# Row sums with held pieces in the order of x, a last search tile scanned in full, and a bias moved to VectorE

## The chip, the cores and the metric

The kernel runs on one core of a Trainium2 chip. The metric is the device time of one execution in microseconds (us). The engines are TensorE (PE, with its weight loads shown as PEld), VectorE (DVE), ScalarE (ACT), GpSimd (POOL) and SyncE (SP, which here only issues DMAs).

## The reference, cut to what matters

`x` is 4096 x 128 and `adj` is 4096 x 4096 (64 MB in float32), with non-negative entries. Four graph layers follow each other, each with a residual and a layer norm:

```
x = layernorm(x + L0(x, adj)); x = layernorm(x + L1(x, adj)); x = layernorm(x + L2(x, adj)); x = layernorm(x + L3(x, adj))

L0: d  = 1/sqrt(rowsum(A));  z = leaky_relu(d * (A @ (d * x)) @ W1 + b1)
    d2 = pairwise squared distances of z;  S = exp(-sqrt(d2)/2), only the 4 nearest of each row kept
    A2 = S + A;  d' = 1/sqrt(rowsum(A2));  out = d' * (A2 @ (d' * x)) @ W2 + b2
L1, L2, L3: three more layers with four more products by A (two, one, one)
```

A product by A needs the scaled `d * x` of all rows, and `d` of a row needs the sum of that whole row of A.

## The kernel before

A is cut into 4 panels of 1024 output rows, and each panel into 16 pieces of 256 input rows (1 MB each, laid out transposed, so that a piece is 128 partitions x 2 x 1024). SP loads pieces into a ring `raw` of 8 buffers, in an order written out by hand; it waits for `raw_free` to say that a buffer is released (L355), and its queue is in order. A piece can be multiplied "whole" (8 float32 matmuls off `raw`) or "split": ACT copies it, rounded, to one of 4 buffers `high` (L474 or L465), DVE forms `low = raw - high` in place (L725 or L730), and PE runs 12 matmuls (high by both parts of x, low by one).

The stages, in order:

- **SUMS** (row sums): pieces `(p, summed_piece(p, t))`, n = 16 p + t, are loaded; DVE adds each to `a_sum[p % 2]` (`add_piece`, L710 to L719). When the 16 pieces of a panel are in, PE sums `a_sum` down the partitions (`read_sums`, L1280, 32 small matmuls at L1134), and `finish(SUMS, p, .)` makes d on ACT and DVE, scales the panel of x (L787, L735, L737), and moves it to its place (ACT's DMA at L490). Step 3 makes a diagonal of d (DVE, L791), from which PE makes `d_bc` (step 4, L1217).
- **SMOOTH** (A @ (d * x)): a piece that arrives for the sums is multiplied as well, if the x that it needs can be there: `EARLY`, 36 pieces, all whole (`product_early`, L1179, matmuls at L1194). The other 28 (`LATE`) are loaded a second time and multiplied afterwards, 5 of them whole (`WHOLE_LATE`) and 23 split (L1203, L1208). The end of each SMOOTH panel (`finish(SMOOTH, p, .)`, steps 1 to 11 on the three engines) is spread over them by `LATE_ENDS`.
- **Search**: 32 tiles of 128 rows. PE makes 4096 scores per row, ACT evicts them (L672), SP stores them to DRAM (L362), DVE reduces them to the maxima of 64 chunks (L1062), finds the 4 best chunks and their indices (`pick_chunks`, L1065, L1067), POOL gathers those chunks back from DRAM (`fetch_chunks`, L410), and DVE finds the 4 best of 256 candidates (`find`, L1080, L1082). `find` lags `pick_chunks` by two tiles; the last two finds come at the end.
- **NEAR** ends each group of 8 tiles (`finish(NEAR, p, .)`: distances, weights, indices `near_i`, the scaled x, rows stored to DRAM at L536).
- **KNN**, GCN1, GCN2, HYPER, NORMED: five full products by A. In KNN, POOL gathers the 4 nearest rows of each row (L433, 32 gathers per panel), then adds the bias b02 to the residual `xr` (L439); DVE weighs the rows (L867, L869); PE adds them to the product (L1141), and multiplies by W2 (`knn_rows`, L1122). DVE then scales (L881), adds `xr` (L882) and normalises (L743 to L757), and the new x goes by DMA (L490) and by `rest_of_x` (L735, L737) to the next stage. The end of panel p runs inside panel p+1 of the same stage, at hand-chosen pieces; in KNN pieces 0 to 8 are whole and 9 to 15 split. In the first panel of KNN pieces 0 to 5 are whole, and ACT has all of `finish(NEAR, 3, .)` in its queue ahead of the copy for piece 6.

## Time and profile before

| | us |
|---|---|
| median of 3 runs | 1661.75 (1661.54 to 1663.21) |
| the profiled execution | 1663.2 |
| its span, first to last instruction | 1661.4 |
| PE busy | 1519.6 (91%) |
| DVE / ACT / POOL busy | 1201.6 / 738.7 / 314.5 |
| mean granted TensorE clock | 0.978 |

The span is the time between the first and the last instruction of the profiled execution. A share of busy time is an average over stages that have different limits, so each part of the change has to be read in its own stage: SUMS and SMOOTH up to 372 us, the search to 614 us, KNN to about 873 us.

### The profile page before, as it was taken

The numbers are of one execution on the slowest core, as the hardware profiler recorded it, in microseconds if no ns is written. First come the engines' busy times: TensorE is split into PE (matmuls) and PEld (weight loads), VectorE is DVE, ScalarE is ACT, GpSimd is POOL, SyncE is SP. The second block draws the span as 40 slices with busy tenths as digits, with TensorE's granted clock in tenths as the row PEclk, the third lists the DMA queues.
The fourth block names the chain that finished last, engine by engine and source line by source line (L and its number), as shares of the span: only waits on it lengthen the run. The fifth ranks groups of instructions, "written<-read, shape, count | busy, mean of one in ns | idle before, by whom it ended". The sixth has DMA issues, their size and how long they took to land.

```text
span 1661.4 us, 17906 instructions
## 1 busy us (share of the span) xinstructions
PE 1519.6 (91%) x5984; PEld 1081.6 (65%) x5984; DVE 1201.6 (72%) x1513; ACT 738.7 (44%) x562; POOL 314.5 (19%) x334
## 2 busy tenths in 40 slices
PE   0388989979999998899999999999999999999997
PEld 0244445758888875466576888877777677767785
DVE  6777636655888987276587777678867788687776
ACT  0000005535565555033235666666656575454443
POOL 0000000003566654788740000000000000000000
PEclk9979989999999999999999999999999999999998
DMA  9959666755878879989888997999979899789992
GB/s 384 410 229 380 244 237 252 303 203 231 316 295 334 343 298 364 345 330 357 344 324 341 370 365 266 366 356 384 375 271 350 341 350 358 271 332 360 354 381 89
DMA packets 84834, 531.78 MB, mean 320 GB/s; under 512 B 12592, under 2 KB 17712, under 8 KB 30000
## 3 DMA queue, kind: packets, MB, share of 16 engines
q1 hardware_dynamic: 61632, 482.37, 74.8%
q10 hardware_dynamic: 14960, 36.18, 5.7%
q0 software_dynamic: 8192, 12.60, 2.4%
q8 instruction: 26, 0.43, 0.1%
q14 instruction: 24, 0.20, 0.0%
HBM read 440.93 MB, written 77.59 MB: 312 GB/s over the span
## 4 chain that ended last, share of the span: by engine, by line
PE 46%; DVE 7%; issue 5%; POOL 2%; ACT 1%; DMA 0%; ACTq 0%; DVEq 0%
PE ps L1169 21%; PE ps L1175 11%; PE ps L1160 10%; DVE low L730 2%; POOL gathered L433 2%; PE ps L1122 2%; ACT high L465 1%; PE ps L1141 1%; DVE t L757 1%; DVE stats L743 1%; PE ps L1127 0%; PE ps L1116 0%; PE ps L1260 0%; DMA gathered<-scaled_rows,near_i 0%; DVE mv L744 0%
## 5 line engine op out<-in xcount | busy, mean ns | idle before, releaser
L730 DVE TENSOR_TENSOR low<-raw,high 128x2048 fp32r<-128x2048 f32 x225 | 505.4, 2289 | 146.0 <-ACT high L465 143.5
L465 ACT ACTIVATE high<-raw 128x2048 fp32r<-128x2048 f32 x225 | 422.6, 1909 | 126.3 <-PE ps L1175 58.0
L1169 PE MATMUL ps<-high,xh 128*128 128x512 f32 x964 | 309.7, 403 | 13.8 <-ACT high L465 11.4
L1169 PE MATMUL ps<-high,xl 128*128 128x512 f32 x964 | 298.2, 391 | 0.0
L1160 PE MATMUL ps<-raw,xh 128*128 128x512 f32 x632 | 277.4, 593 | 1.1 <-ACT scores L672 1.1
L1175 PE MATMUL ps<-low,xh 128*128 128x512 f32 x964 | 259.0, 390 | 5.6 <-DVE low L730 5.6
L1169 PEld LDWEIGHTS ps<-high,xh 128*128 128x128 f32 x964 | 179.3, 189 | 63.4 <-ACT high L465 14.7
L1175 PEld LDWEIGHTS ps<-low,xh 128*128 128x128 f32 x964 | 180.4, 188 | 46.8 <-DVE low L730 9.4
L1160 PEld LDWEIGHTS ps<-raw,xh 128*128 128x128 f32 x632 | 119.3, 190 | 138.1 <-issue 134.7
L1169 PEld LDWEIGHTS ps<-high,xl 128*128 128x128 f32 x964 | 181.5, 188 | 38.4
L1194 PE MATMUL ps<-raw,xh 128*128 128x512 f32 x328 | 154.1, 631 | 30.1 <-issue 15.6
L672 ACT ACTIVATE scores<-ps 128x1024 f32<-128x1024 f32 x128 | 131.2, 1026 | 105.3 <-PE ps L1330 100.2
L433 POOL DMA_INDIRECT gathered<-scaled_rows,near_i x128 | 160.6, 1255 | 55.8 <-issue 55.7
L1062 DVE TENSOR_REDUCE chunk_max<-scores 128x64 f32<-128x4096 f32 x32 | 141.4, 4419 | 40.1 <-ACT scores L672 39.7
L718 DVE TENSOR_TENSOR a_sum<-a_sum,raw 128x2048 f32<-128x2048 f32 x60 | 137.5, 2292 | 36.7 <-DMA raw<-at 34.8
L1194 PEld LDWEIGHTS ps<-raw,xh 128*128 128x128 f32 x328 | 66.0, 204 | 115.2 <-issue 104.4
L410 POOL DMA_INDIRECT t<-score_rows,chunk_row x128 | 121.5, 949 | 64.5 <-issue 46.2
L1325 PE MATMUL ps<-xh,z_tile_h 128*128 128x512 f32 x256 | 102.0, 398 | 4.8 <-DVE h_rows L813 4.8
L1327 PE MATMUL ps<-xh,z_tile_l 128*128 128x512 f32 x256 | 101.8, 398 | 0.0
L1326 PE MATMUL ps<-xl,z_tile_h 128*128 128x512 f32 x256 | 101.6, 397 | 0.0
L1330 PE MATMUL ps<-h_rows,ones_r 128*128 128x512 f32 x256 | 101.5, 396 | 0.0
L493 ACT ACTIVATE t<-ps 128x1024 f32 (+1 forms) x16 | 16.4, 1027 | 165.3 <-PE ps L1141 132.1
(181 smaller groups left out, 1223.6 us busy)
## 6 DMA issues: line engine op xcount, KB each, us to landing
raw<-at SPq DMA_DIRECT2D x396, 1024.0 KB, 6.1
score_rows<-scores SPq DMA_DIRECT2D x32, 2048.0 KB, 6.8
xh<-t ACTq DMA_DIRECT2D x24, 512.0 KB, 6.2
xr<-x_in ACTq DMA_DIRECT2D x12, 512.0 KB, 8.8
x_after<-t ACTq DMA_DIRECT2D x12, 512.0 KB, 7.0
xr<-x_after ACTq DMA_DIRECT2D x12, 512.0 KB, 6.6
t<-score_rows,chunk_row POOLq DMA_INDIRECT x128, 5.8
scaled_rows<-t ACTq DMA_DIRECT2D x4, 512.0 KB, 8.7
```

The costliest lines, as they stand in the source:

```text
L410: pool.indirect_dma_start(out=cands[:, at_buffer, n * CHUNK:(n + 1) * CHUNK], out_offset=None, in_=score_rows[tile][:, :], in_offset=bass. ...
L433: pool.indirect_dma_start(out=gathered[:, k, n, :], out_offset=None, in_=scaled_rows[:, :], in_offset=bass.IndirectOffsetOnAxis(ap=near_i[ ...
L465: act.activation(high[:, q % HI], raw[:, slot_of(s, q)], ACT.Copy).then_inc(hi_ready, 1)
L672: act.activation(scores[tile % 2][:, pair * PW:(pair + 1) * PW], ps[:, pair * PW:(pair + 1) * PW], ACT.Copy).then_inc(flag("scores_out"), 1)
L718: ins = TT(a_sum[:, p % 2], a_sum[:, p % 2], raw[:, q % RAW], ALU.add)
L730: TT(low[:, slot], raw[:, slot], high[:, q % HI].bitcast(F32), ALU.subtract).then_inc(lo_ready, 1)
L1062: dve.tensor_reduce(out=chunk_max[:, i, :], in_=scores[i][:, :].rearrange("p (c d) -> p c d", d=CHUNK), op=ALU.max, axis=AX.X).then_inc(fl ...
L1160: last = mm(acc(p, i * BANK, BANK), xf[b][:, at_tile + j, :], chunk(raw[:, slot, j], i), start=(q, j) == (0, 0), stop=False)
L1169: mm(acc(p, i * BANK, BANK), x_part[:, at_tile + j, :], chunk(high[:, q % HI, j], i), start=(q, j) == (0, 0) and x_part is xh[b], stop=False)
L1175: last = mm(acc(p, i * BANK, BANK), xh[b][:, at_tile + j, :], chunk(low[:, slot, j], i), start=False, stop=(q, j) == (PIECES - 1, JT - 1) ...
L1194: last = mm(acc(p, i * BANK, BANK, SMOOTH), xf[BUF[SMOOTH]][:, JT * q + j, :], chunk(raw[:, n % RAW, j], i), start=(q, j) == (0, 0), stop= ...
L1325: mm(dst, z_tile_h[k % 2][:, :], chunk(zh, i), start=True, stop=False)
```

## The change

Four edits. First, in SUMS the pieces of a panel are summed in another order, and the last four of panels 1 to 3 (`held`) are loaded not to the ring but to the four `high` buffers, which nothing else uses then. Their products are taken later (`products_held`, called before piece 4 of panel 2, before piece 6 of panel 3, and before late piece 4), so that PE does not meet them straight after `read_sums`. SP waits for `held_free` before it loads a held buffer again. `read_sums(3)` comes before piece 9 of panel 3. DVE does the steps 0 and 2 of a panel's end after two adds of the next panel, and step 3 after the third. The late pieces have another order, 7 of 28 are whole, and the steps of SMOOTH's ends lie elsewhere. Second, the last of the 32 search tiles is not stored or gathered: DVE takes the top 8 and their indices from all 4096 scores (`find_in_row`). Third, the bias of KNN is added by DVE, after its wait for `knn_rows`, and no more by POOL. Fourth, the eight parts of `normalise` all count on `y_up`, without a wait for seven of them.

```diff
+SUM_ORDER = ((4, 5, 6, 7, 8, 9, 10, 11, 12, 13, 14, 15, 0, 1, 2, 3), (8, 9, 10, 11, 12, 0, 1, 2, 3, 13, 14, 15, 4, 5, 6, 7),
+             (0, 1, 2, 3, 12, 13, 14, 15, 4, 5, 6, 7, 8, 9, 10, 11), tuple(range(PIECES)))
+
+
 def summed_piece(p, t):
 
-    return (t + PER_X * (p + 1)) % PIECES
-
-
-
-
-EARLY = [(p * PIECES + t, p, summed_piece(p, t)) for p in range(1, PANELS)
-         for t in range(PIECES - PER_X * (p + 1), PIECES)]
-LATE = [(2, q) for q in range(12, 16)] + [(1, q) for q in range(8, 16)] + [(0, q) for q in range(16)]
+    return SUM_ORDER[p][t]
+
+
+
+
+EARLY = [(p * PIECES + t, p, summed_piece(p, t)) for p in range(1, PANELS) for t in range(PIECES)
+         if summed_piece(p, t) < PER_X * (p + 1)]
+LATE = [(1, q) for q in range(8, 12)] + [(2, q) for q in range(12, 16)] + [(1, q) for q in range(12, 16)] + \
+    [(0, q) for q in range(16)]
 SUMMED = PANELS * PIECES
 SMOOTHED = EARLY + [(SUMMED + i, p, q) for i, (p, q) in enumerate(LATE)]
 STREAMED_AS = {n: m for m, (n, _, _) in enumerate(SMOOTHED)}
-DONE_AT = {p: 1 + max(n for n, a, _ in SMOOTHED if a == p) for p in range(PANELS)}
+LAST_OF = {p: max(n for n, a, _ in SMOOTHED if a == p) for p in range(PANELS)}
 assert sorted((p, q) for _, p, q in SMOOTHED) == [(p, q) for p in range(PANELS) for q in range(PIECES)]
 assert len(EARLY) % HI == 0
 
+HELD_AT = PIECES - PER_X
+
+
+def held(n):
+
+    return PIECES <= n < SUMMED and n % PIECES >= HELD_AT
+
+
+
+
+RING_AT = {n: i for i, n in enumerate([n for n in range(SUMMED) if not held(n)] +
+                                      [SUMMED + i for i in range(len(LATE))])}
+HELD_BEFORE = {2: 4, 3: 6}
+SUMS_BEFORE = {3: 9}
+LAST_HELD_BEFORE = 4
+
 LATE_ENDS = [[] for _ in LATE]
-LATE_ENDS[0] = [(SUMS, 3, 4)]
-for i, (p, step) in enumerate((p, step) for p in (3, 2, 1) for step in range(PIECES)):
-    LATE_ENDS[1 + i // 2].append((SMOOTH, p, step))
-
-WHOLE_LATE = (0, 1, 8, 15, 22)
+LATE_ENDS[LAST_HELD_BEFORE] = [(SUMS, 3, 4)]
+for p, at_piece in ((3, 5), (2, 11), (1, 17)):
+    for i, steps in enumerate(((1,), (3,), (5,), (6, 7), (8, 9), (10, 11))):
+        LATE_ENDS[at_piece + i] += [(SMOOTH, p, step) for step in steps]
+
+WHOLE_LATE = (0, 1, 2, 3, 10, 16, 22)
...
+        raw_held = at_byte("raw_held", [HI, JT, PW], F32, high_at)
...
+        def buffer(n):
+
+            return raw_held[:, n % PIECES - HELD_AT] if held(n) else raw[:, RING_AT[n] % RAW]
+
+        def wait_loaded(eng, n):
+
+            if held(n):
+                eng.wait_ge(held_in[n % PIECES - HELD_AT], 16 * (n // PIECES))
+            else:
+                eng.wait_ge(loaded[RING_AT[n] % RAW], 16 * (RING_AT[n] // RAW + 1))
+
+        def released(n):
+
+            return RAW + RING_AT[n] + 1
...
+                if held(n):
+                    if p > 1:
+                        sp.wait_ge(held_free, PER_X * (p - 2) + n % PIECES - HELD_AT + 1)
+                    sp.dma_start(buffer(n), at[p, q]).then_inc(held_in[n % PIECES - HELD_AT], 16)
+                else:
+                    sp.wait_ge(raw_free, RING_AT[n] + 1)
+                    sp.dma_start(buffer(n), at[p, q]).then_inc(loaded[RING_AT[n] % RAW], 16)
 
             def store_scores():
 
-                for tile in range(TILES):
+                for tile in range(TILES - 1):
...
-            for tile in range(TILES - 3, TILES):
+            for tile in range(TILES - 3, TILES - 1):
...
-                pool.wait_ge(xr_in, 16 * xr_count(KNN, p))
-                pool.tensor_tensor(rows(xr[:, :]), rows(xr[:, :]),
-                                   b02_bc[:, :].unsqueeze(1).to_broadcast([P, KT, D]), ALU.add)\
-                    .then_inc(flag("knn_xb"), 1)
...
-                    act.wait_ge(flag("chunks_reduced"), TILES)
-                    for stored_of in scores_stored:
-                        act.wait_ge(stored_of, 16 * TILES // 2)
+                    act.wait_ge(flag("found"), TILES)
+                    act.wait_ge(scores_stored[0], 16 * TILES // 2)
...
+                wait_loaded(act, n)
+                act.wait_ge(held_free, PER_X * (PANELS - 1))
+                if m >= len(EARLY) + HI:
+                    act.wait_ge(raw_free, released(SMOOTHED[m - HI][0]))
+                act.activation(high[:, m % HI], buffer(n), ACT.Copy).then_inc(hi_ready, 1)
...
             for p in range(PANELS):
-                for t in range(PIECES):
-                    if p > 0 and t == 4:
-                        finish(SUMS, p - 1, 4)
-                    if t == 5:
-                        finish(SUMS, p, 0)
+                if p > 0:
+                    finish(SUMS, p - 1, 4)
+                finish(SUMS, p, 0)
...
-                    if k < KT - 1:
-                        last.then_inc(flag(f"y_part{s}"), 1)
-                dve.wait_ge(flag(f"y_part{s}"), (KT - 1) * (p + 1))
-                last.then_inc(flag(f"y_up{s}"), 1)
+                    last.then_inc(flag(f"y_up{s}"), 1)
...
+                        in_chunks = KT - 1 if p == PANELS - 1 else KT
+                        found_at = tiles(near_i, place(s, p))
+                        near.link(STT(found_at[:, 0:in_chunks], near_c[:, 0, 0:in_chunks], float(CHUNK),
+                                      near_in[:, 0:in_chunks, :], ALU.mult, ALU.add))
+                        if in_chunks < KT:
+                            dve.tensor_copy(found_at[:, in_chunks:KT], top_at[:, in_chunks:KT, 0:TOP])\
+                               .then_inc(flag("row_found"), 1)
+                            dve.wait_ge(flag("row_found"), 1)
...
-                        dve.wait_ge(flag("knn_xb"), p + 1)
                         ch = ln[s]
                         ch.begin(p)
+                        dve.wait_ge(xr_in, 16 * xr_count(s, p))
+                        ch.link(TT(rows(xr[:, :]), rows(xr[:, :]), b02_bc[:, :].unsqueeze(1).to_broadcast([P, KT, D]),
+                                   ALU.add))
...
-                    if p > 0 and t == 0:
+                    if p > 0 and t == 1:
+                        finish(SUMS, p - 1, 0)
+                        finish(SUMS, p - 1, 2)
+                    if p > 0 and t == 2:
                         finish(SUMS, p - 1, 3)
-                finish(SUMS, p, 0)
-                finish(SUMS, p, 2)
-            finish(SUMS, 3, 3)
+            for step in (0, 2, 3):
+                finish(SUMS, 3, step)
...
+            def find_in_row(tile):
+
+                k, i = tile % KT, tile % 2
+                dve.wait_ge(flag("scores_out"), 4 + 4 * (tile + 1))
+                dve.max(out=top_v[:, k, :], in_=scores[i][:, :]).then_inc(flag("scanned"), 1)
+                dve.wait_ge(flag("scanned"), scans(tile, False) + 1)
+                dve.max_index(out=top_at[:, k, :], in_max=top_v[:, k, :], in_values=scores[i][:, :])\
+                   .then_inc(flag("found"), 1)
+
             for tile in range(TILES):
                 p, k = tile // KT, tile % KT
-                pick_chunks(tile)
-                if tile >= 2:
+                if tile == TILES - 1:
                     find(tile - 2)
+                    find_in_row(tile)
+                else:
+                    pick_chunks(tile)
+                    if tile >= 2:
+                        find(tile - 2)
                 if p > 0:
                     for step in {1: (0,), 4: (3,), 6: (6,), 7: (8,)}.get(k, ()):
                         finish(NEAR, p - 1, step)
-            for tile in range(TILES - 2, TILES):
-                find(tile)
+            find(TILES - 2)
...
+            def products_held(p):
+
+                for t in range(HELD_AT, PIECES):
+                    product_early(STREAMED_AS[PIECES * p + t])
+
             for p in range(PANELS):
-                for t in range(PIECES):
-                    if p > 0 and t == PIECES - PER_X:
+                for t in range(HELD_AT if p > 0 else PIECES):
+                    if p > 0 and t == 4:
+                        finish(SUMS, p - 1, 4)
+                    if t == HELD_BEFORE.get(p):
+                        products_held(p - 1)
+                    if t == SUMS_BEFORE.get(p):
                         read_sums(p)
                     n = PIECES * p + t
                     if n in STREAMED_AS:
@@ -1294,15 +1365,16 @@
                     else:
 
                         pe.wait_ge(flag("sums_steps"), n + 1)
-                        pe.wait_ge(raw_free, RAW + n)
+                        pe.wait_ge(raw_free, released(n) - 1)
                         pe.sem_inc(raw_free, 1)
                 if p == 0:
                     pe.wait_ge(consts_in, 16 * 11)
                     pe.wait_ge(consts_up, 5)
-                    read_sums(0)
-                if p < PANELS - 1:
-                    finish(SUMS, p, 4)
+                if p not in SUMS_BEFORE:
+                    read_sums(p)
             for i, ends in enumerate(LATE_ENDS):
+                if i == LAST_HELD_BEFORE:
+                    products_held(PANELS - 1)
                 for end in ends:
```

## Rows read from the trace of the kernel before

**Rows 1.** The page's second part: DMA's busy share in 40 slices of the span.

```profile
DMA  9959666755878879989888997999979899789992
```

**Rows 2.** Stretches of the span: per engine busy us, granted clock, DMA share, GB/s.

```profile
110.40:114.00 3.60, 3.53 (x4) 1.50 (x5) 3.60 (x3) 0.00 (x0) 0.00 (x0) 0.50 0.00 0
```

**Rows 3.** The timeline of PE, SUMS and SMOOTH: start, us, instruction, idle before.

```profile
98.86 6.43 PE L1134 MATMUL ps<-ones,a_sum 128*128 128x1 f32 x32 [2.02 <-DVE a_sum L718]
...
110.47 17.00 PE L1194 MATMUL ps<-raw,xh 128*128 128x512 f32 x32 [5.18 <-issue]
...
157.63 3.80 PE L1134 MATMUL ps<-ones,a_sum 128*128 128x1 f32 x32
...
182.70 1.88 PE L1217 MATMUL ps<-xr,ones 128*128 128x512 f32 x4
...
184.89 41.44 PE L1194 MATMUL ps<-raw,xh 128*128 128x512 f32 x96 [0.30 <-PE ps L1217]
...
253.39 7.11 PE L1194 MATMUL ps<-raw,xh 128*128 128x512 f32 x16 [0.30 <-PE ps L1217]
```

**Rows 4.** The timeline of DVE in SUMS.

```profile
56.56 0.17 DVE L776 COPY a_rows<-ps 128x8 f32<-128x8 f32 x1 [7.29 <-PE ps L1134]
...
60.70 1.23 DVE L715 COPY a_sum<-raw 128x2048 f32<-128x2048 f32 x1
...
62.98 35.83 DVE L718 TENSOR_TENSOR a_sum<-a_sum,raw 128x2048 f32<-128x2048 f32 x15
...
132.22 2.29 DVE L718 TENSOR_TENSOR a_sum<-a_sum,raw 128x2048 f32<-128x2048 f32 x1 [1.09 <-DMA raw<-at]
```

**Rows 5.** The timeline of PE in the late pieces.

```profile
283.63 1.93 PE L1208 MATMUL ps<-low,xh 128*128 128x512 f32 x4 [1.83 <-DVE low L725]
...
351.03 1.07 PE L1208 MATMUL ps<-low,xh 128*128 128x512 f32 x4
...
353.75 1.07 PE L1208 MATMUL ps<-low,xh 128*128 128x512 f32 x4
```

**Rows 6.** The timeline of DVE at the end of the search.

```profile
621.12 1.23 DVE L737 TENSOR_TENSOR xl<-t,x_cut 128x1024 fp32r<-128x1024 f32 x1
...
632.52 0.43 DVE L1080 MAX8 top_v<-t 128x8 f32<-128x256 f32 x1 [5.36 <-DMA t<-score_rows,chunk_row]
```

**Rows 7.** The timeline of POOL at the end of the search.

```profile
610.39 0.94 POOL L410 DMA_INDIRECT t<-score_rows,chunk_row  x1 [0.30 <-issue]
```

**Rows 8.** The gathers of L410 from 590 to 640 us: their landing.

```profile
DMA to landing us min/median/max: 3.8/6.1/7.0
```

**Rows 9.** DVE's MAX8 at L1065 and L1080: duration in ns, min/median/max.

```profile
L1065 DVE MAX8 chunk_v<-chunk_max x32: 227/228/229, 387.4 to 618.9; 128x8 f32<-128x64 f32 x32
...
L1080 DVE MAX8 top_v<-t x30: 418/421/423, 403.0 to 619.5; 128x8 f32<-128x256 f32 x30
```

**Rows 10.** The timeline of PE in the first KNN panels.

```profile
642.04 1.22 PE L1169 MATMUL ps<-high,xh 128*128 128x512 f32 x2 [6.74 <-ACT high L465]
...
702.73 3.78 PE L1141 MATMUL ps<-ident,t 128*128 128x128 f32 x16 [7.46 <-DVEq L875]
```

**Rows 11.** The timeline of POOL in KNN.

```profile
644.47 2.86 POOL L433 DMA_INDIRECT gathered<-scaled_rows,near_i  x1 [17.57 <-issue]
...
745.97 2.36 POOL L439 TENSOR_TENSOR xr<-xr,b_bc 128x1024 f32<-128x1024 f32 x1
```

**Rows 12.** The timeline of DVE in KNN.

```profile
716.45 1.22 DVE L881 TENSOR_TENSOR t<-ps,d_col 128x1024 f32<-128x1024 f32 x1
...
741.23 2.19 DVE L869 SCALAR_TENSOR_TENSOR t<-gathered,near_s,t 128x128 f32<-128x128 f32 x8 [0.27 <-DVE t L867]
...
743.68 4.81 DVE L869 SCALAR_TENSOR_TENSOR t<-gathered,near_s,t 128x128 f32<-128x128 f32 x8 [0.25 <-DVE t L869]
```

**Rows 13.** The timeline of PE at GCN1's first panel.

```profile
889.40 0.70 PE L1169 MATMUL ps<-high,xh 128*128 128x512 f32 x2 [1.86 <-issue]
```

**Rows 14.** Waits of PE from 700 to 900 us: total, times, longest.

```profile
PE ps L1175 <- DVE low L730: 5.0, 6, 1.3
```

More of the change, by code:

```diff
@@ L241, in build @@
         raw_free = sem("raw_free")
+        held_in = [sem(f"held_in{i}") for i in range(PER_X)]
+        held_free = sem("held_free")
         hi_ready, lo_ready = sem("hi_ready"), sem("lo_ready")
@@ L724, in low_late @@
                 dve.wait_ge(hi_ready, SPLIT.index(m) + 1)
-                TT(low[:, n % RAW], raw[:, n % RAW], high[:, m % HI].bitcast(F32), ALU.subtract).then_inc(lo_ready, 1)
+                TT(low[:, RING_AT[n] % RAW], buffer(n), high[:, m % HI].bitcast(F32), ALU.subtract).then_inc(lo_ready, 1)
             def low_part(s, p, q):
@@ L795, in finish @@
                     if q == 1:
-                        dve.wait_ge(raw_free, RAW + DONE_AT[p])
+                        if held(LAST_OF[p]):
+                            dve.wait_ge(held_free, PER_X * (PANELS - 1))
+                        else:
+                            dve.wait_ge(raw_free, released(LAST_OF[p]))
                         dve.wait_ge(flag("d_bc_up"), PANELS)
@@ L830, in finish @@
                         near.link(TT(near_c[:, 0], near_c[:, 0], near_c[:, 2], ALU.add))
-                        near.link(STT(tiles(near_i, place(s, p)), near_c[:, 0], float(CHUNK), near_in[:, :, :],
-                                      ALU.mult, ALU.add))
+                        in_chunks = KT - 1 if p == PANELS - 1 else KT
[6 more added lines that the diff above has]
+                            dve.wait_ge(flag("row_found"), 1)
                     if q == 3:
@@ L1194, in product_early @@
                             last = mm(acc(p, i * BANK, BANK, SMOOTH), xf[BUF[SMOOTH]][:, JT * q + j, :],
-                                      chunk(raw[:, n % RAW, j], i), start=(q, j) == (0, 0),
+                                      chunk(buffer(n)[:, j], i), start=(q, j) == (0, 0),
                                       stop=(q, j) == (PIECES - 1, JT - 1))
-                    last.then_inc(raw_free, 1)
+                    last.then_inc(held_free if held(n) else raw_free, 1)
                     return
@@ L1208, in product_early @@
                         last = mm(acc(p, i * BANK, BANK, SMOOTH), xh[BUF[SMOOTH]][:, JT * q + j, :],
[L1209 removed]
+                                  chunk(low[:, RING_AT[n] % RAW, j], i), start=False, stop=(q, j) == (PIECES - 1, JT - 1))
                 last.then_inc(raw_free, 1)
```

42 lines of the change are left out of this document (18 added, 24 removed).

## The prediction, made before the changed kernel was run

> **What bounds the kernel now.** I read the page first: PE is busy 91% of the span, so only places where PE stands, or runs at the lower clock, can give much. The page's row of DMA shares has dips near the start [rows 1]; a slice is 41.5 us, and the third one, 83 to 125 us, moves little. So I read the timelines of PE and DVE there. PE does nothing for the product until 79.9 us, and then comes three times the same figure: `read_sums`, a hole, products at a low rate. After the sums of panel 1 (98.86 to 105.3) PE stands until 110.47, of which 5.18 us are an unexplained wait, and then four pieces take 17.0 us; twelve in a row take 41.44, which is 3.45 a piece [rows 3]. The hole is the chain from the sums to the scaled x: DVE copy at 56.56, next add at 60.70, so 4.1 us on DVE [rows 4], and the DMA that moves x. At 110.4 to 114 the granted clock is 0.50 (1.2 GHz) and DMA moves nothing [rows 2]: the ring is full of pieces whose products wait for that x. The adds that follow come at the rate at which PE releases buffers: the last of the four products ends at 127.5 and the add of the piece that takes its place starts at 132.22 [rows 3, 4], 4.8 us later.
>
> Behind SUMS the late pieces are PE's: split pieces follow each other every 2.72 us (351.03 to 353.75), with one real stall, 1.83 us for `low` [rows 5]. At the end of the search PE stands 6.74 us, for a copy that is queued on ACT behind NEAR, and then 7.46 us, until the gathered rows are weighed [rows 10]. In KNN PE waits for `low` 5.0 us in six places, two in each of three panels [rows 14], and 1.86 us at 887.5, for the x that the bias and norm of KNN's last panel make [rows 13].
>
> **Part 1, the sums.** I rebuilt PE's course in SUMS from durations of before.
> - DVE first. Panel 0 is as before. DVE adds pieces 0 and 1 of panel 1 inside its wait for `read_sums(0)`, does the chain (60.70), then piece 2, the diagonal, and 13 adds. With 2.39 an add (35.83/15) and 1.1 for the diagonal (62.98 - 60.70 less the copy of 1.23) [rows 4]: 60.7 + 2.4 + 1.1 + 31.1 = 95.3. The four products that panel 1 now allows end by about 87, so DVE is the bound here.
> - `read_sums(1)` at the low clock, 6.4 [rows 3]: 101.7. From there PE always has a product whose x is ready, while DVE's chain (4.1) and its DMA run beside it.
> - PE then does 36 whole pieces (32 early ones, 4 late ones), `read_sums` twice at 3.8, and three times the 1.88 of L1217 [rows 3]. The first four pieces cost between 13.8 and 17.0; I take 15.5, as PE has just been busy and not idle. 101.7 + 15.5 + 32 x 3.45 + 7.6 + 5.6 = 240.8.
> - Does a wait come in between? `read_sums(2)` starts at 146.7; panel 2's adds end at 101.7 + 4.1 + 2.4 + 1.1 + 31.1 = 140.4, 6 us ahead. `read_sums(3)` starts near 197.3; its last piece lands in a held buffer that PE releases near 186.9; with 4.8 and an add of 2.4 it is ready at 194.1, 3 us ahead. SP's queue is in order, so the ring's loads for panel 3 stand behind the held ones of panel 2, until 133; the four pieces of panel 2 that they need released are passed at 133 too, so nothing is lost.
> - Late pieces. Before, from 260.3 (253.39 + two pieces) to 354.8 (353.75 + 1.07) there are 94.5 us for 26 pieces [rows 3, 5]. After, 24 remain, two split ones fewer: less 5.4. The stall of 1.83, with the slow clock behind it (four matmuls in 1.93, not 1.07, and half a us more), about 3.2 in all [rows 5], was three DVE instructions of SMOOTH's step 11 between two split pieces; they now lie at whole pieces 10, 16 and 22. Against it, ACT can't copy into `high` before the held products are done, so the first split pieces come just in time. Copy 1.9 and subtraction 2.3 behind a PE that has 1.88 (L1217) and then 1.8 of high matmuls: 0.5, and about 0.3 twice: 1.1. So 240.8 + 94.5 - 5.4 - 3.2 + 1.1 = 327.8, 27.0 earlier than 354.8. The two whole pieces more (0.73 each) are in the count.
>
> Bounds: with 17.0 for the first four and a stall of 4 somewhere, 21; with 13.8 and no start stalls, 30.
>
> **Part 2, the last tile.** What PE waits for at 642 and at 702.7 hangs on DVE's last `find`, which starts at 632.52 and ends 0.95 later, at 633.5 [rows 6]. After: the gather for tile 29 is issued by 610.39 + 0.94 [rows 7] and lands 3.8 to 7.0 later, median 6.1 [rows 8]: 617.4. `find(29)` 0.95; then the scan. No MAX8 of 4096 is in the trace; 64 take 0.228 and 256 take 0.421 [rows 9], so 1.0 ns an element, 4.3 for 4096, and as much for the index search: 8.8 with its load. Then `rest_of_x`, 0.7 + 1.23 [rows 6], and `find(30)`, whose candidates were in by 626.2: 617.4 + 0.95 + 8.8 + 1.95 + 0.95 = 630.1, 3.4 earlier than 633.5. Bounds 2.5 and 5.7 by the landing. It is worth that in full: NEAR, the store of rows, POOL's first gather (644.47 [rows 11]) and the weighed rows at 702.7 move with it, PE meets both waits. The copy of the last tile's indices (about 0.2 on DVE) hides in DVE's wait for ACT's exponent.
>
> **Part 3, the bias.** On DVE it is one more instruction of 128x1024, as L881, 1.22 [rows 12], 1.25 with its wait. It stands after the wait for `knn_rows`, so nothing before it hides it. In three panels the `low` of pieces 13 and 14 are queued behind it and PE already waits for them [rows 14]; in the last, PE waits for the moved x [rows 13]. So 4 x 1.25 = 5.0 lost. POOL loses 2.36 us four times [rows 11], but its gathers after the first panel are ahead of PE (no wait at the later L1141), and in the first the bias came behind them: gain 0. Bounds: 1, if the norms find slack, and 12, if each longer wait brings the low clock (L1141 took 3.78 at 702.73 [rows 10], 1.95 at 760.6: 1.8 each).
>
> One rule speaks for the bias's move. The trace shows eight weighings take 4.81 us at 743.68, when POOL's bias runs, and 2.19 at 741.23 [rows 11, 12]. The Trainium skill (SBUF — State Buffer, "SBUF: two separate sides") says that VectorE with two SBUF inputs and a GpSimd instruction share a port pair under an exclusive lock. The trace agrees: 2.6 us more beside 2.36 of POOL. By the rule DVE gets up to 2.6 back in three panels, and the bias would cost nothing; by the rows DVE is idle right after those weighings, so it is 0. I take 0.
>
> **Part 4, `y_up`.** In the trace the next DVE instruction follows the eighth of L757 within 0.1 us; 0.
>
> **Sum.** The profiled span is 1661.4 in an execution of 1663.2; the median of the runs, 1661.75, lies 1.45 below that execution. 1661.4 - 27.0 - 3.4 + 5.0 = 1636.0 for the span, and the same difference, -25.4, from the median: 1636.3.
>
> **The rivals.**
> - *The bias costs nothing.* For it: the freed port above. Against: the six waits for `low`. 1636.3 - 5.0 = 1631.3.
> - *The bias costs the clock too.* For it: a wait of 1.83 was followed by slow matmuls [rows 5]. Against: those of 1.86 and 1.3 were not. Four times 1.8: 1643.5.
> - *The held refill is late.* Four loads for panel 3 have 3 us to spare before `read_sums(3)`; should DMA need 8 to 12 us from release to add, PE stands 1 to 5 us and runs slow for some 2: 1643.
> - *The change does not do what it says*, and the wait for x only moves: PE meets x in two of three panels (5.2 + 2.5 each): 1652.
> - *Slower.* One mechanism: the late split pieces never get ahead. ACT's copy and DVE's subtraction in series are 4.2 us against 2.72. Over 21 pieces that is up to 31 us; it decides from 1.2 us a piece on. Against it: DVE needs 2.29 a piece, less than PE, and before there was one such stall in 23 pieces. 1666.
>
> **Chances.** Forecast 0.62; bias free 0.10; bias with clock 0.08; late refill 0.12; wait only moved 0.05; slower 0.03. The range takes the first four cases and the bounds of part 1: 1628 to 1647. A measurement of this kernel tells about 0.2% (3.3 us) from no change. Faster 0.95, same 0.02, slower 0.03.
>
> **What would show it.** In the profile after: no idle PE behind `read_sums(2)` and `read_sums(3)`; DMA without a gap after 100 us; the last SMOOTH product near 328; DVE's two scans of about 4.3 us, PE idle about 3 and not 6.7 before KNN's piece 6; in each KNN panel one wait for `low` 1.2 us longer. Wrong it would be, if `read_sums(3)` waits for adds, if the first split pieces stall more than a us in all, or if the products after 101.7 stay at the lower clock for more than one piece in four.

## The result, and the profile after

The changed kernel takes 1641.16 us (median of 4 runs, 1640.45 to 1645.96), the kernel before 1661.64 (1658.70 to 1663.21). The ratio is 0.9885, with a 95% interval of 0.9862 to 0.9908: faster by 1.15%. The forecast was 1636.3, in a range of 1628 to 1647. The page's row of DMA shares of the changed kernel; the dip of the third slice, 5 in [rows 1], is gone:

```profile
DMA  9999756737888889799698996999969899699892
```

DMA is not without a gap after 100 us, as the forecast had it. From 240 to 250 us it moves nothing, while PE (its busy time stands first behind the length) works on:

```profile
240.00:250.00 10.00, 9.43 (x26) 4.50 (x25) 2.29 (x1) 4.50 (x3) 0.00 (x0) 1.00 0.00 0
```

PE multiplies the held pieces up to 245, and they free no buffer of the ring. It cost nothing that the rows show: the late pieces behind it took no longer than forecast.

Places of the two timelines show where the time went:

| time, us | before | after | gained so far |
|---|---|---|---|
| end of SMOOTH's last late product | 354.8 | 333.5 | 21.3 |
| first matmul of the search | 372.6 | 353.1 | 19.5 |
| first matmul of KNN | 614.4 | 595.1 | 19.3 |
| rows added in KNN, first panel | 702.7 | 678.1 | 24.6 |
| rows added, last panel | 864.6 | 843.1 | 21.5 |
| span | 1661.4 | 1644.1 | 17.3 |

So the sums gave 21, the last tile some 5, and the bias took 3 back in KNN. After the last added rows the code differs by the bias ahead of the moved x and by the fourth edit. That stretch took 796.8 us before and 801.0 here, but 794.4 to 795.6 in the five experiments below (3, 5, 6, 7, 8) that leave both as the change has them. The profiled execution (1645.96) is the slowest of the four runs; the other three are at 1640.45 to 1641.41.

**The sums.** PE's timeline, changed kernel (start, us, instruction, idle before), against [rows 3]:

```profile
95.10 6.98 PE L1196 MATMUL ps<-ones,a_sum 128*128 128x1 f32 x32 [10.48 <-DVE a_sum L758]
101.95 16.87 PE L1256 MATMUL ps<-raw,xh 128*128 128x512 f32 x32
...
120.84 13.97 PE L1256 MATMUL ps<-raw_held,xh 128*128 128x512 f32 x32 [0.30 <-PE ps L1279]
...
148.38 3.63 PE L1196 MATMUL ps<-ones,a_sum 128*128 128x1 f32 x32
151.87 15.68 PE L1256 MATMUL ps<-raw,xh 128*128 128x512 f32 x32
...
204.66 27.02 PE L1256 MATMUL ps<-raw,xh 128*128 128x512 f32 x56
231.51 13.90 PE L1256 MATMUL ps<-raw_held,xh 128*128 128x512 f32 x32
245.25 1.88 PE L1279 MATMUL ps<-xr,ones 128*128 128x512 f32 x4
```

Before, the second and the third hole were these (the first is in [rows 3]):

```profile
166.64 16.23 PE L1194 MATMUL ps<-raw,xh 128*128 128x512 f32 x32 [5.21 <-issue]
...
235.37 15.99 PE L1194 MATMUL ps<-raw,xh 128*128 128x512 f32 x32 [5.17 <-issue]
```

All three holes are gone: behind `read_sums(1)`, (2) and (3) products follow at once, at 101.95, 151.87 and 204.66. From 70 us on PE's only wait of more than half a us is the forecast one, for panel 1's adds. But the products behind `read_sums` are not at 3.45 us a piece: four take 16.87 and 15.68, where four others take 13.97, and seven take 27.02 instead of 24.2. Above what the full clock would give, that is 3.0 + 1.8 + 2.8 = 7.6 us; before, it was 3.1 + 2.3 + 2.1 = 7.5. Behind `read_sums` the change filled the holes and got nothing of the clock back. Stretches of the changed kernel, with the granted clock third from the end:

```profile
148.40:151.90 3.50, 3.50 (x34) 3.50 (x32) 0.00 (x0) 0.00 (x0) 0.00 (x0) 1.00 1.00 421
151.90:154.00 2.10, 2.10 (x4) 0.92 (x5) 1.64 (x6) 0.22 (x1) 0.00 (x0) 0.56 1.03 429
154.00:156.00 2.00, 2.00 (x4) 0.86 (x3) 1.93 (x3) 0.00 (x0) 0.00 (x0) 0.61 1.00 418
156.00:158.00 2.00, 2.00 (x6) 0.81 (x5) 1.97 (x2) 0.00 (x0) 0.00 (x0) 1.00 1.08 381
...
204.70:208.00 3.30, 3.30 (x5) 1.45 (x6) 2.78 (x8) 0.21 (x1) 0.00 (x0) 0.50 0.67 278
```

During `read_sums(2)` the clock is 1.00 (2.4 GHz), PE is busy all the time, and right behind it the clock is 0.56, then 0.61, that is mostly 1.2 GHz; the same at 204.7. DVE's timeline (the copy that follows the last add of panel 1, and the last held add of panel 2 and of panel 3), against [rows 4]:

```profile
94.97 1.22 DVE L755 COPY a_sum<-raw 128x2048 f32<-128x2048 f32 x1
...
139.77 2.29 DVE L758 TENSOR_TENSOR a_sum<-a_sum,raw_held 128x2048 f32<-128x2048 f32 x1 [1.33 <-DMA raw_held<-at]
...
195.35 2.29 DVE L758 TENSOR_TENSOR a_sum<-a_sum,raw_held 128x2048 f32<-128x2048 f32 x1 [0.89 <-DMA raw_held<-at]
```

The last held add of panel 3 ends at 197.6, 2.9 us ahead of `read_sums(3)` at 200.55: the forecast's margin. In the late pieces the starting stalls are these two, against [rows 5]:

```profile
247.55 0.70 PE L1265 MATMUL ps<-high,xh 128*128 128x512 f32 x2 [0.42 <-ACT high L516]
...
249.79 1.20 PE L1270 MATMUL ps<-low,xh 128*128 128x512 f32 x4 [0.15 <-DVE low L765]
```

**The last tile.** DVE at the end of the search, against [rows 6, 9]: `find(29)`, the two scans of 4096, `find(30)`.

```profile
595.00 0.42 DVE L1130 MAX8 top_v<-t 128x8 f32<-128x256 f32 x1
...
595.87 4.41 DVE L1139 MAX8 top_v<-scores 128x8 f32<-128x4096 f32 x1
...
600.39 4.42 DVE L1141 FIND_INDEX8 top_at<-top_v,scores 128x8 uint32<-128x4096 f32 x1
...
606.80 0.43 DVE L1130 MAX8 top_v<-t 128x8 f32<-128x256 f32 x1
```

`find(30)` ends at 607.76, 12.6 us after KNN's first matmul; before, the last find ended 19.0 after it. PE's wait ahead of piece 6 falls from 6.74 us to 0.31 [rows 10], where the forecast had about 3:

```profile
616.30 0.72 PE L1231 MATMUL ps<-high,xh 128*128 128x512 f32 x2 [0.31 <-ACT high L507]
...
678.14 3.51 PE L1203 MATMUL ps<-ident,t 128*128 128x128 f32 x16 [9.79 <-DVEq L921]
```

But POOL's first gather comes 29.0 us after KNN's first matmul, before 30.0 [rows 11]. The next three fences are POOL's timeline, ACT's queue (the store of the scaled rows), and POOL again at tile 29's last gather [rows 7]:

```profile
591.13 0.95 POOL L457 DMA_INDIRECT t<-score_rows,chunk_row  x1 [0.30 <-issue]
...
624.13 1.87 POOL L480 DMA_INDIRECT gathered<-scaled_rows,near_i  x1 [24.33 <-issue]
```

```profile
613.13 0.38 ACTq L578 DMA_DIRECT2D scaled_rows<-t  x1
```

The store was issued at 613.13, and its rows were there at 624.13, 11.0 us; before it was 5.6, from this issue to the gather at 644.47 [rows 11]:

```profile
638.85 0.38 ACTq L536 DMA_DIRECT2D scaled_rows<-t  x1
```
Still PE's add came 83.0 us after KNN's first matmul, before 88.3.

**The bias.** The new instruction, and PE's waits from 613 to 870 us (total, times, longest), against [rows 12, 14]:

```profile
691.29 1.22 DVE L927 TENSOR_TENSOR xr<-xr,b_bc 128x1024 f32<-128x1024 f32 x1
```

```profile
PE ps L1203 <- DVEq L921: 9.8, 1, 9.8
PE ps L1237 <- DVE low L770: 8.3, 7, 1.5
```

Of the 8.3 us, three waits for `low` of piece 13 are 1.45 to 1.48 each, before 0.33 to 0.44. PE at GCN1's first panel, against [rows 13]:

```profile
869.66 1.19 PE L1231 MATMUL ps<-high,xh 128*128 128x512 f32 x2 [3.62 <-issue]
```

It waited 3.62 for the moved x, and the two matmuls then took 1.19, not 0.70. This wait is no fixed quantity. In five experiments with the same code at this place it was 0.21, 0.45, 0.78, 1.36 and none, with the bias on POOL it was none in three, and the 1.86 of the kernel before was none in experiment 4.

### The profile page after: what moved, and what is told of

It reads as the page before. It is cut to its first block, busy times and chain, and to the rows that moved or that the text cites. A ratio compares the mean times of both kernels' runs of the same rounds, so it can differ in the third digit from the quotient of the medians.

```text
span 1644.1 us, 17889 instructions
## 1 busy us (share of the span) xinstructions
PE 1520.3 (92%) x5976; PEld 1081.6 (66%) x5976; DVE 1197.3 (73%) x1511; ACT 733.8 (45%) x560; POOL 292.9 (18%) x326
## 4 chain that ended last, share of the span: by engine, by line
PE 75%; DVE 11%; issue 6%; ACT 2%; POOL 2%; DMA 0%; ACTq 0%; DVEq 0%
PE ps L1231 22%; PE ps L1237 11%; PE ps L1222 10%; PE ps L1256 9%; PE ps L1397 4%; PE ps L1399 4%; PE ps L1402 4%; PE ps L1398 4%; DVE low L770 3%; POOL gathered L480 2%; DVE a_sum L758 2%; PE ps L1184 2%; PE ps L1196 2%; ACT high L507 1%; PE ps L1265 1%
## 5 line engine op out<-in xcount | busy, mean ns | idle before, releaser
L1222 PE MATMUL ps<-raw,xh 128*128 128x512 f32 x632 | 277.0, 593 | 1.1 <-ACT scores L712 1.1
L1222 PEld LDWEIGHTS ps<-raw,xh 128*128 128x128 f32 x632 | 119.3, 190 | 137.6 <-issue 134.2
L1112 DVE TENSOR_REDUCE chunk_max<-scores 128x64 f32<-128x4096 f32 x31 | 137.0, 4419 | 40.0 <-ACT scores L712 39.5
L480 POOL DMA_INDIRECT gathered<-scaled_rows,near_i x128 | 152.0, 1187 | 63.2 <-issue 62.7
L457 POOL DMA_INDIRECT t<-score_rows,chunk_row x124 | 117.8, 950 | 61.4 <-issue 46.6
L758 DVE TENSOR_TENSOR a_sum<-a_sum,raw 128x2048 f32<-128x2048 f32 x48 | 110.0, 2292 | 13.0 <-DMA raw<-at 10.3
L1256 PE MATMUL ps<-raw,xh 128*128 128x512 f32 x248 | 115.8, 627 | 0.8 <-PEq L1369 0.5
L1256 PEld LDWEIGHTS ps<-raw,xh 128*128 128x128 f32 x248 | 49.6, 202 | 63.3 <-issue 62.9
```

The source lines that it names most:

```text
L480: pool.indirect_dma_start(out=gathered[:, k, n, :], out_offset=None, in_=scaled_rows[:, :], in_offset=bass.IndirectOffsetOnAxis(ap=near_i[ ...
L758: ins = TT(a_sum[:, p % 2], a_sum[:, p % 2], buffer(n), ALU.add)
L1222: last = mm(acc(p, i * BANK, BANK), xf[b][:, at_tile + j, :], chunk(raw[:, slot, j], i), start=(q, j) == (0, 0), stop=False)
L1256: last = mm(acc(p, i * BANK, BANK, SMOOTH), xf[BUF[SMOOTH]][:, JT * q + j, :], chunk(buffer(n)[:, j], i), start=(q, j) == (0, 0), stop=(q, ...
```

## The experiments

All times are medians; the kernel before was at 1660.4 to 1662.8 in the same sessions. The changed kernel is the reference of most expectations, but was timed in the first session alone: a difference to it carries another 1 to 2 us, and the stages of the timelines are the closer reading.

**1. The bias back on POOL.**

```diff
+                pool.wait_ge(xr_in, 16 * xr_count(KNN, p))
+                pool.tensor_tensor(rows(xr[:, :]), rows(xr[:, :]), b02_bc ..., ALU.add).then_inc(flag("knn_xb"), 1)
...
+                        dve.wait_ge(flag("knn_xb"), p + 1)
...
-                        dve.wait_ge(xr_in, 16 * xr_count(s, p))
-                        ch.link(TT(rows(xr[:, :]), rows(xr[:, :]), b02_bc ..., ALU.add))
```

> The changed kernel with the bias of KNN back on POOL; all else as changed. Theory of the forecast, amended by the trace after: the bias on DVE delays four places, 1.2 us in each of three panels (PE's wait for low of piece 13 goes back from 1.46 to about 0.3) and the wait for the moved x at GCN1's first panel from 3.6 to about 1.9 us, with the low clock after it (2.4 us) gone: 4.8 to 7.2 us faster than the changed kernel. Rival (freed port pair): POOL's bias holds up DVE's weighings by 2 to 2.6 us each, which would cost as much as the move: no difference in time; the weighings beside POOL's bias would again show 4 to 5 us instead of 2.2.

1633.35 us (1631.90 to 1634.09), ratio 0.9834 (0.9814 to 0.9855): 7.8 faster than the changed kernel. From the first to the last added rows 160.9 us (changed kernel 165.0), behind them 793.6 instead of 794.4 to 801.0. So by the stages the bias on DVE costs 4.1 and, behind the last added rows, about 1.5 (793.6 against 795.1, the mean of the five), 5.6 us in all; by the medians it is 7.8. PE's three waits for `low` of piece 13 are 0.30 to 0.35 again, as expected. Runs of one kernel spread by 1 to 5 us, so the two readings don't contradict each other, and I go by the stages. The port pair: DVE and POOL of this kernel, beside each other.

```profile
768.54 2.19 DVE L919 SCALAR_TENSOR_TENSOR t<-gathered,near_s,t 128x128 f32<-128x128 f32 x8 [0.27 <-DVE t L917]
770.98 4.81 DVE L919 SCALAR_TENSOR_TENSOR t<-gathered,near_s,t 128x128 f32<-128x128 f32 x8 [0.25 <-DVE t L919]
```

```profile
772.70 2.35 POOL L486 TENSOR_TENSOR xr<-xr,b_bc 128x1024 f32<-128x1024 f32 x1
```

The eight weighings of 2.2 us take 4.81 while POOL adds the bias, as before, and it costs nothing: DVE then stands 1.77 us for the next gather, and 14.9 us for ACT's next copy. The Trainium skill's rule (SBUF — State Buffer, "SBUF: two separate sides") is an exclusive lock on the pair: the trace agrees, with 2.6 us more beside 2.35 of POOL (2.24 without POOL's add, in the changed kernel). The rival built on it fell all the same.

**2. The bias on DVE, but earlier.**

```diff
-    KNN: {... "dve": {0: (0, 1, 2), 5: (3,), 8: (8, 9, 10)}},
+    KNN: {... "dve": {0: (0, 1, 2), 5: (3, 4), 8: (8, 9, 10)}},
...
+                    if q == 4:
+                        dve.wait_ge(xr_in, 16 * xr_count(s, p))
+                        TT(rows(xr[:, :]), rows(xr[:, :]), b02_bc ..., ALU.add).then_inc(flag("knn_xb"), 1)
...
+                        dve.wait_ge(flag("knn_xb"), p + 1)
...
-                        dve.wait_ge(xr_in, 16 * xr_count(s, p))
-                        ch.link(TT(rows(xr[:, :]), rows(xr[:, :]), b02_bc ..., ALU.add))
```

> The changed kernel with DVE's bias instruction moved ahead, to the fourth step of a KNN panel's end, where DVE waits 12 to 16 us for the next copy on ACT, so that neither the wait for knn_rows nor the low parts stand before it. Theory: its 1.22 us are then hidden in all four places, waits for low of piece 13 about 0.3, the wait at GCN1's first panel about 1.9 us: 4.8 to 7.2 us faster than the changed kernel, the same as with POOL. Rival: the cost is in the port or in DVE's total work, not in the place: no gain.

1635.60 us (1634.90 to 1636.71), ratio 0.9847 (0.9828 to 0.9867): 5.6 faster than the changed kernel. First to last added rows 161.3, behind them 794.1. The same instruction on the same engine is all but free at another place: 0.9 us above POOL in the two stretches. By the medians it is 2.2 slower than with POOL. In the profiles 1.7 us lie ahead of the first added rows (84.4 us after KNN's first matmul against 82.7), where neither edit acts: the scaled rows took 12.8 us from the store's issue to the first gather (612.96 to 625.73) against 9.8 (613.05 to 622.82).

**3. `read_sums` with 128 columns.**

```diff
-                        last = mm(ps[:, col + k:col + k + 1], src[:, k * P:(k + 1) * P], ones[:, 0:1],
+                        last = mm(ps[:, col + k * P:col + (k + 1) * P] if wide else ps[:, col + k:col + k + 1],
+                                  src[:, k * P:(k + 1) * P], ones[:, :] if wide else ones[:, 0:1],
...
-                        dve.tensor_copy(c[:, 0, :], ps[:, E1:E1 + KT]).then_inc(flag("a_rows_up"), 1)
+                        dve.tensor_copy(c[:, 0, :], rows(e1)[:, :, 0]).then_inc(flag("a_rows_up"), 1)
...
-                sums_down("sums_read", E1, a_sum[:, p % 2, 0], a_sum[:, p % 2, 1])
+                sums_down("sums_read", E1, a_sum[:, p % 2, 0], a_sum[:, p % 2, 1], wide=True)
```

> The changed kernel in which each of the 32 small matmuls of read_sums has 128 columns of ones instead of 1; the readers take every 128th column, so the sums are the same. Theory (what the forecast missed): after read_sums the granted clock is 0.5 for 2.5 to 4 us though PE never stood, because matmuls of one column hardly count as work; with 128 columns the clock stays at 1.0, products after read_sums(2) take 13.9 and not 15.7, the seven after read_sums(3) 24.2 and not 27.0: the held products end 4 to 5 us earlier (240.5 instead of 245.2), the kernel is 4 us faster. Cost of the 128 columns: none, as transposes of 128 columns take 0.12 us each like the matmuls of one. Rival: the fall of the clock comes from the change of operands or a wait that the rows don't show; then the products stay at 15.7 and 27.0, and time is the same, or read_sums takes longer.

1630.54 us (1629.55 to 1632.05), ratio 0.9821 (0.9801 to 0.9842): 10.6 faster than the changed kernel. PE's timeline and two stretches of this kernel:

```profile
93.35 5.47 PE L1196 MATMUL ps<-ones,a_sum 128*128 128x128 f32 x32 [10.18 <-DVE a_sum L758]
98.66 13.90 PE L1257 MATMUL ps<-raw,xh 128*128 128x512 f32 x32
...
142.12 3.73 PE L1196 MATMUL ps<-ones,a_sum 128*128 128x128 f32 x32
145.69 13.90 PE L1257 MATMUL ps<-raw,xh 128*128 128x512 f32 x32
...
192.59 3.73 PE L1196 MATMUL ps<-ones,a_sum 128*128 128x128 f32 x32
196.16 24.20 PE L1257 MATMUL ps<-raw,xh 128*128 128x512 f32 x56
```

```profile
98.60:102.00 3.40, 3.40 (x11) 1.59 (x10) 2.75 (x8) 0.21 (x1) 0.00 (x0) 1.00 1.02 424
...
145.70:149.00 3.30, 3.30 (x10) 1.52 (x9) 2.72 (x8) 0.21 (x1) 0.00 (x0) 1.00 1.03 429
```

Behind every `read_sums` the clock is now 1.00, and four products take 13.90. SMOOTH ends at 322.2, 11.3 us earlier: 3.0 at the first four products, 1.8 and 2.8 behind the next two `read_sums`, and 3.8 in `read_sums` itself (6.96 to 5.19, 6.98 to 5.47, 4.25 to 3.73). I had expected 4, since I had not counted the products behind `read_sums(1)`, nor `read_sums(0)` and `read_sums(1)` themselves, which run at the low clock behind PE's idle time. At the full clock 32 matmuls of 128 columns take 3.73 and of one column 3.63.

**4. The same in the kernel before.** The edit is that of experiment 3.

> The kernel before, with read_sums of 128 columns instead of 1, all else as before. Question: is the low clock behind read_sums there by the matmuls of one column or by the hole of 5.2 us after them? Before: the four products after the three holes take 17.0, 16.2 and 16.0, against 13.9 at the full clock. Theory: either is enough; read_sums itself gets faster where it is at the low clock (6.4 to about 5.3, and 7.0 to 5.2 for the first), but the holes of 5.2 still bring the low clock: products again near 16 to 17, the kernel 1 to 4 us faster than before, against 10.6 in the changed kernel. Rival: the columns alone set the clock; products then take 13.9, and the gain is 8 to 10 us here too.

1658.41 us (1656.19 to 1660.09), ratio 0.9974 (0.9962 to 0.9986): 4.3 faster. PE's timeline:

```profile
97.77 5.47 PE L1134 MATMUL ps<-ones,a_sum 128*128 128x128 f32 x32 [2.15 <-DVE a_sum L718]
108.41 15.65 PE L1195 MATMUL ps<-raw,xh 128*128 128x512 f32 x32 [5.18 <-issue]
...
163.18 15.58 PE L1195 MATMUL ps<-raw,xh 128*128 128x512 f32 x32 [5.22 <-issue]
...
230.97 15.81 PE L1195 MATMUL ps<-raw,xh 128*128 128x512 f32 x32 [5.18 <-issue]
```

The clock behind the first hole, against [rows 2]:

```profile
108.40:112.40 4.00, 3.99 (x6) 1.76 (x7) 3.90 (x4) 0.00 (x0) 0.00 (x0) 0.57 0.00 0
```

Behind the holes of 5.2 us four products still take 15.65, 15.58 and 15.81, where the kernel before has 17.00, 16.23 and 15.99 and the full clock 13.9. So a hole alone is enough for the low clock (this kernel), and the one-column matmuls alone are enough too (the changed kernel, where no hole is left); filling the holes leaves the second.

**5. The held products at once.**

```diff
-HELD_BEFORE = {2: 4, 3: 6}
+HELD_BEFORE = {2: 0, 3: 0}
-LAST_HELD_BEFORE = 4
+LAST_HELD_BEFORE = 0
```

> The changed kernel with the held products taken straight after the sums of their panel (before piece 0 of panels 2 and 3, before late piece 0), all else as changed. Theory: PE meets the chain to the scaled x again, three holes of 5.2 us behind read_sums, and the clock is low in any case: the held products of panel 3 end 13 to 17 us later, the kernel 13 to 17 us slower than the changed one, that is little faster than before. Rival: the gain comes from DVE's adds that run on during read_sums and from the ring that stays free, not from the place of the products: then under 5 us slower.

1668.30 us (1667.19 to 1676.89), ratio 1.0056 (1.0037 to 1.0076): 27.1 slower than the changed kernel, and slower than before. The place of the products carries the whole gain of part 1 and more. PE's timeline:

```profile
112.04 16.40 PE L1256 MATMUL ps<-raw_held,xh 128*128 128x512 f32 x32 [9.70 <-issue]
...
162.17 6.99 PE L1196 MATMUL ps<-ones,a_sum 128*128 128x1 f32 x32 [3.40 <-DVE a_sum L758]
179.59 16.76 PE L1256 MATMUL ps<-raw_held,xh 128*128 128x512 f32 x32 [10.43 <-issue]
```

Two holes, not three: at late piece 0 three products stand between. But they are of 9.70 and 10.43 us, and not 5.2. The move of panel 1's x, from issue to landing, first here and then in the kernel before, where DMA stood at that time:

```profile
DMA to landing us min/median/max: 7.4/7.4/7.4
```

```profile
DMA to landing us min/median/max: 2.9/2.9/2.9
```

With a free ring the loads go on, and the x that PE waits for takes 7.4 us among them instead of 2.9. In the changed kernel the same move takes 7.5, and four products hide it. The rest of the 28.9 us by which SMOOTH ends later: `read_sums(2)` waits 3.4 for adds and runs at the low clock (6.99 for 3.63), and panel 3's `read_sums` waits 0.55. My theory was right in kind and 10 us short; the rival fell.

**6. SUMS as before, all other edits.** SUMS, SMOOTH and their queues are those of the kernel before.

> The kernel before with all edits except the one of the sums: last tile scanned in full, bias on DVE, y_up counted by eight; SUMS and SMOOTH as before. Theory: the parts add up. SMOOTH ends at 354.8 as before; from the first KNN matmul to the first added rows 83.0 us as after the change (before: 88.3); the bias costs 3.8 us in three panels and about 1.5 behind them: net 0, that is within 2 us of the kernel before, and part 1 is worth all of the 19 to 20 us. Rival: part 1 gave less and the smaller edits give together more than 3 us of gain.

1662.71 us (1656.07 to 1668.27), ratio 1.0007 (0.9990 to 1.0023). By the medians the other three edits are together worth nothing, within 3 us either way, as the 5 us of the tile and the 5.6 of the bias cancel; the gain of the change is that of part 1. The profile of this run is less tidy. The rows are added 83.0 us after KNN's first matmul, as expected, but SMOOTH ends at 357.6, 2.8 us later than in the kernel before with the same code up to there, and behind it this kernel gains 4.1. So the end of SMOOTH is known to some 3 us, and part 1's 21.3 may be as much as 24.

**7. The last tile as before.** SP stores 32 tiles again, POOL fetches 32, and DVE runs `pick_chunks` and `find` for tile 31 in place of `find_in_row`; ACT's wait ahead of piece 6 and the indices are those of before.

```diff
-                for tile in range(TILES - 1):
+                for tile in range(TILES):
...
-                    find_in_row(tile)
...
-            find(TILES - 2)
+            for tile in range(TILES - 2, TILES):
+                find(tile)
```

> The changed kernel with the last search tile again stored, gathered and found in 256 candidates. Theory: from the first KNN matmul to the end of the last find 19.0 us again and not 12.6, and to the first added rows 88.3 and not 83.0: 5.3 us slower than the changed kernel, about 1646.5. Rival (the forecast's size): 3.4 us. Rival: DVE's scan is hidden anyway, because POOL's gathers are what the first added rows wait for and their start moved by 1.0 us only: 1 us.

1646.62 us (1642.99 to 1648.38), ratio 0.9911 (0.9894 to 0.9929): 5.5 slower than the changed kernel. The stage reading is less: KNN's first matmul to the first added rows 86.9 us against 83.0. The runs spread by 5 us, so 4 to 5.5 is what I can tell, and the rival of 1 us is out. The last find ends 19.0 us after KNN's first matmul again, and the scaled rows are there 5.9 us after the store's issue. With the last tile scanned in full that took 9.8 to 12.8 us in seven profiles, and with it stored and gathered 5.6 to 5.9 in three.

**8. Loads held back for the store of rows.**

```diff
+                    if s == KNN and is_first(p) and t == 12:
+                        sp.wait_ge(rows_stored, 16 + 16 * PANELS)
```

> The changed kernel in which SP's loads of KNN's first panel wait from piece 12 on until the last scaled rows are stored. Question: after the change the store of those rows took 11.0 us from issue (613.1) to POOL's first gather (624.1), before 5.6, so that of 6.4 us gained ahead of it only 1.0 reached the gathers. Theory: the store shares the DMA engines with the loads of raw pieces, which go on since PE no longer stands; with the loads held back it takes 5.6 to 7 again, the first gather starts 4 to 5 us earlier relative to the first KNN matmul (24 to 25 us, not 29.0), the first added rows come 1 to 4 us earlier (more gathers then fall beside DVE's subtractions, at 1.9 us and not 0.94 each), and the kernel is 1 to 4 us faster. Rival: the small packets of the store and of the move of x set its time: same time, or slower as PE waits for piece 12.

1637.86 us (1635.32 to 1642.88), ratio 0.9865 (0.9842 to 0.9889): 3.3 faster than the changed kernel by the medians, but the runs of the two overlap (1640.45 to 1645.96 there), so the stage has to tell. ACT's queue, POOL and PE of this kernel:

```profile
611.40 0.38 ACTq L580 DMA_DIRECT2D scaled_rows<-t  x1
```

```profile
615.34 2.38 POOL L482 DMA_INDIRECT gathered<-scaled_rows,near_i  x1 [17.28 <-issue]
```

```profile
672.92 3.57 PE L1205 MATMUL ps<-ident,t 128*128 128x128 f32 x16 [6.26 <-DVEq L923]
```

From the store's issue to the first gather 3.9 us instead of 11.0; the first gather comes 22.0 us after KNN's first matmul instead of 29.0; PE's wait falls from 9.79 to 6.26, and the add comes at 79.6 instead of 83.0. Of 7.0 us, 3.4 arrive: ten gathers, not seven, now run beside DVE's subtractions, at 1.9 us and more each instead of 0.94. The rival of the small packets fell.

**9 and 10. The findings together.** Experiments 1 and 3, and then 8 as well.

> The changed kernel with both findings: read_sums with 128 columns and the bias on POOL. Theory: the two places are far apart and add up: 1641.2 - 10.6 - 7.8 = 1622.8 by the medians so far, 1624 by the stage readings (11.3 and 5.4). Rival: the gain of one is lost in the other's wait (the first added rows wait for the gathers in both): 1628 or more.

1624.57 us (1622.93 to 1624.89), ratio 0.9772 (0.9756 to 0.9789).

> The changed kernel with all three findings: read_sums with 128 columns, the bias on POOL, and SP's loads of KNN's first panel held from piece 12 on until the scaled rows are stored. Theory: they add up: 1624.6 - 3.3 = 1621.3. Rival: with the bias on POOL and PE earlier at the first added rows the hold makes PE wait for piece 12: 1625 or more.

1620.99 us (1620.22 to 1622.01), ratio 0.9758 (0.9731 to 0.9786). Experiments 1 and 3 give 16.6 us together, of 7.8 + 10.6 = 18.4 apart, and the cleared rows 3.6 more, of 3.3 apart; here the runs of the two kernels do not overlap, and the rows are there 4.3 us after the store's issue. This kernel beats both, by 2.4% and 1.2%.

## Why the prediction came out as it did

The direction and the places held, but one step of part 1 missed, and part of the closeness is luck; the forecast was 4.9 us too fast. Its sum was 27.0 + 3.4 - 5.0 = 25.4 us. Up to the last added rows the timelines give 21.3 for the sums, 2.0 lost from there to KNN, 5.3 for the last tile, and 3.1 lost in KNN (the bias cost 4.1 there by experiment 1, and the rest of the change gave 1.0 back): 21.5. Behind them 1.2 to 2.4 us more are gained in the five experiments with the change's code, and 4.2 lost in the profiled execution. The medians give 20.5, which these readings bracket and don't reach to the last us. The steps:

- **Part 1, PE's course in SUMS: the step that was mis-sized.** It had "36 whole pieces, `read_sums` twice at 3.8", with all but the first four pieces at 3.45, and came to 240.8. Measured: 247.1 (245.25 + 1.88). The first four took 16.87 for 15.5, the four behind `read_sums(2)` 15.68 for 13.8, the seven behind `read_sums(3)` 27.0 for 24.2; experiment 3 gives each of them back. I had blamed the slow products in [rows 3] on the holes, and experiment 4 shows that the holes are enough for it; but the one-column matmuls of `read_sums` go ahead of the low clock without any hole, and that term was missing. The forecast had 1.7 us for the low clock behind `read_sums` and the changed kernel lost 7.6: about what part 1 fell short of its 27.0.
- The waits in between: right. Panel 3's refill had 2.9 us to spare (forecast 3), and DVE's course was met: panel 1's adds end where the next panel's copy begins, at 94.97 (forecast 95.3).
- The signs of being wrong did not come: `read_sums(3)` did not wait for adds, the first split pieces stalled 0.57 us, and the products ran at the low clock for some 15 us (twice the 7.6 lost) of 145, not for one piece in four. One sign of being right failed, DMA without a gap (the result shows it stand at 240 to 250).
- The late pieces: 87.0 us forecast from 240.8 to the last product, 86.4 measured. The small stalls were 0.42 and 0.15 (forecast 1.1 in all); the stall of 1.83 [rows 5] is gone.
- Behind SMOOTH 1.8 us were lost that nobody forecast: 19.6 us to the search instead of 17.8, at the low clock (0.50 from 341 to 346 us). It is the clock: 16 small matmuls at L1196 take 3.41 us there, 1.84 before. Eight of the ten experiment kernels have 18.4 to 19.6, with a mean granted clock of 0.64 to 0.74 in the stretch, and two have 17.8 and 0.81 as before, one of them (experiment 10) with all the new SUMS code. So it isn't bound to an edit, and why the clock comes back in some executions and not in others stays open.
- **Part 2**: 3.4 forecast, 5.3 in the trace, 4 to 5.5 by experiment 7, inside its bounds in the trace, by a path that the forecast did not have, so that its size is partly luck. DVE's last find ended 6.4 us earlier against KNN's first matmul, not 3.4. The scans were right (4.41 and 4.42 against 4.3 each). `find(29)` did not wait: its rows, issued by 592.1, were in by 595.0, within 2.9 us, where I took the median of 6.1. "It is worth that in full" was wrong: of 6.4 us ahead of the store only 1.0 reached the first gather, since the store met the loads (experiment 8). Another 3.4 came because fewer gathers ran beside DVE's subtractions, seven at 1.9 us instead of nine.
- **Part 3**: 5.0 forecast, 5.6 by experiment 1. The three waits of 1.1 each were right; the fourth place, the moved x, was read off a wait of 1.86 that comes and goes in the same code. "Nothing before it hides it" is a matter of its place, as experiment 2 shows.
- **Part 4**: 0 forecast. PE's waits for `high` in the three panels from 460 to 575 us behind the last added rows (1.4 to 1.8 each before and in experiment 4, 4.6 in all) are 3.7 to 3.9 in all in the changed kernel and in the nine experiments that have the fourth edit. That is under 1 us, and as no experiment takes this edit alone, its cause is not shown.
- **The rivals.** Refill late: it was not. Bias free: fell. Bias with the low clock: seen once, in the profiled execution (3.62 and slow matmuls), in none of the experiments' profiles (at most 1.36). The wait for x that only moves: it did not; but experiment 5 shows that it is one line away. Split pieces that never get ahead: fell.

## What to carry to other kernels

When a wait is filled with other work, ask what clock the work will run at, and what PE did just before: here a run of one-column matmuls, PE 100% busy by the trace, stood ahead of the low clock as a hole did, and giving them 128 columns was free and worth 10.6 us, half as much as the whole change. Read the granted clock behind such a run, not its busy share. A wait read off one profile may not be there in the next: the one for the moved x was between 0 and 3.6 us in the same code. An instruction's price is that of its place in the queue (four instructions of 1.22 us on DVE cost 5.6 us in one place and 0.9 four steps earlier). And a transfer that was fast because another stage stood will be slower when the stall is gone.

## What the runs showed of the hardware

- After 32 one-column matmuls in a row, PE never idle, the granted clock was 0.50 to 0.61 for the next 3 to 4 us; after 32 of 128 columns in the same place it was 1.00. The durations at the full clock hardly differ: 3.63 and 3.73 us.
- A 512 KB move within SBUF landed after 2.9 us with DMA idle and 7.4 with the loads running; a 512 KB store of rows of 512 bytes gave its rows to the first gather after 3.9 to 4.3 us with the loads held back, and after 9.8 to 12.8 with them running.
- POOL's issue of one indirect gather took 0.94 us, and 1.90 while DVE ran its float32 subtractions (two inputs in SBUF). The Trainium skill (SBUF — State Buffer, "SBUF: two separate sides") says that POOL can't write descriptors while DVE runs an instruction in a two-port mode. In this trace the issue takes twice as long beside a plain two-input instruction.
- MAX8 and the index search over 4096 float32 values took 4.41 and 4.42 us, 1.08 ns an element, as a reduction over as many does (4.42).
